# 98 tiles of 128 rows in place of 100 of 125 in a graph layer with thirty feed-forward steps

## The edit

Tiles have 128 rows, the last one 84 real rows. There are 98 of them: the first round has 18, and its fifth lane holds two tiles instead of four in each of its 30 steps. The messages of 20 tiles are made ahead of the loop instead of 22; the loop has the same 39 trips of two. The early stage has 119 steps instead of 130. The sums of the first round stay in `x_cur` and are not stored and loaded again, and transfers that were split at partition 112 go as one.

```diff
-R = 125
-TILES = N // R
+R = 128
+TILES = -(-N // R)
-ROUNDS = TILES // ROUND
+ROUNDS = -(-TILES // ROUND)
-PARTS = ((0, 112), (112, R))
-EARLY_G = 22
-EARLY_X = ROUND
+FIRST_ROUND = TILES - ROUND * (ROUNDS - 1)
+EARLY_G = FIRST_ROUND + 2
+EARLY_X = FIRST_ROUND
-EARLY_STEPS = LEAD + -(-MUL_EARLY // PER_STEP)
+EARLY_STEPS = LEAD + -(-MUL_EARLY // PER_STEP) + 1
-QUAD_STEP = (103, 104, 105, 106, 120)
-QUAD_RSTD = (306, 309, 312, 315, 351)
-NORM_LAG = (6, 6, 6, 6, 4)
-START_STEP = 110
-START_SHIFT, START_TRANSPOSE = 117, 121
-START_RSTD = (327, 330, 333)
-START_NORM = (339, 342)
+QUAD_STEP = (103, 104, 105, 106, 108)
+QUAD_RSTD = (310, 313, 316, 319, 328)
+NORM_LAG = (5, 5, 5, 5, 6)
+START_STEP = 109
+START_SHIFT, START_TRANSPOSE = 114, 116
+START_RSTD = (330, 333, 336)
+START_NORM = (337, 339)
+BY_ACT_HALF, BY_POOL_HALF = (0,), (1,)
+def unit_tiles(n):
+    return FIRST_ROUND % QT if n < TRIPS * SLOTS and n % QUADS == QUADS - 1 else QT
+def first_tile(r):
+    return 0 if r == 0 else FIRST_ROUND + (r - 1) * ROUND
...
             def load_x(r, u):
-                for p, e in PARTS:
-                    sp.dma_start(x_cur[p:e, bass.ds(u * 2 - 2, QT), :], rows(x1_d, r * ROUND + (u * 2 - 2), QT)[p:e]).then_inc(S("x_cur_loaded"), 16)
+                sp.dma_start(x_cur[:, bass.ds(u * 2 - 2, QT), :], rows(x1_d, first_tile(r) + (u * 2 - 2), QT)).then_inc(S("x_cur_loaded"), 16)
...
-            for q in range(QUADS):
-                sp.wait_ge(S("early_summed"), q + 1)
-                sp.dma_start(rows(x1_d, QT * q, QT), lane(x_cur, q)).then_inc(S("early_x_stored"), 16)
...
-                for t in tiles:
+                for t in tiles if unit_tiles(n) == QT else BY_POOL_HALF:
...
-                nc.scalar.activation(v_high[b][:], TR[:, :, 0:4 * R], ACT.Copy, bias=1.0).then_inc(S("transposed_copied"), 1)
+                banks = unit_tiles(n) // 2
+                nc.scalar.activation(v_high[b][:, 0:banks], TR[:, 0:banks, 0:4 * R], ACT.Copy, bias=1.0).then_inc(S("transposed_copied"), 1)
...
-            def quad_multiply(b, parts, done):
-                for t in range(QT):
+            def quad_multiply(b, tiles, parts, done):
+                for t in range(tiles):
```

More of the change, by code:

```diff
@@ L23 @@
 ROUND = QT * QUADS
-ROUNDS = TILES // ROUND
+ROUNDS = -(-TILES // ROUND)
 SLOTS = 3 * QUADS
 TRIPS = STEPS // 3
-PARTS = ((0, 112), (112, R))
-EARLY_G = 22
-EARLY_X = ROUND
+FIRST_ROUND = TILES - ROUND * (ROUNDS - 1)
+EARLY_G = FIRST_ROUND + 2
+EARLY_X = FIRST_ROUND
+assert FIRST_ROUND % 2 == 0 and ROUND - QT < FIRST_ROUND <= ROUND
 G_TRIPS = (TILES - EARLY_G) // 2
@@ L139, in gathered, with quad_tiles @@
     return f"gathered_odd{k}", gathers_of(j) * 16 * len(range(k * PER_STEP, min(KC, (k + 1) * PER_STEP)))
+def unit_tiles(n):
+    return FIRST_ROUND % QT if n < TRIPS * SLOTS and n % QUADS == QUADS - 1 else QT
+def quad_tiles(q):
+    return unit_tiles(q)
+def first_tile(r):
+    return 0 if r == 0 else FIRST_ROUND + (r - 1) * ROUND
 def build(nc, x, src, dst, ew, w_gnn, wq, wk_t, wv_t, wo_t, bo, gk, bk, gv, bv, ln_w, ln_b, wf_t, bf, out):
[L143 to L146 removed]
+    xn_d = nc.dram_tensor("xn_d", [TILES * R, D], F32).ap()
+    x1_d = nc.dram_tensor("x1_d", [TILES * R, D], F32).ap()
+    gen_d = nc.dram_tensor("gen_d", [TILES * R + R, D], F32).ap()
     def rows(t, tile, n=1):
@@ L313, in build, with lane, product @@
         K_ACC = [MM[0][:, 1, :], MM[1][:, 1, :]]
[L315 to L321, removed]
+        def lane(t, q, tiles):
+            return t[0:R, q * QT:q * QT + tiles, :]
+        def product(b, tiles):
+            return MM[b][0:R, 0:tiles // 2].rearrange("p k (t f) -> p (k t) f", f=D)
         dst_blocks = dst.rearrange("(b k) -> b k", k=BLOCK)
@@ L394, in g_uncovered @@
                 sp.wait_ge(S("messages_copied"), j)
-                row = sp.value_load(gen_row[0:1, j:j + 1], min_val=0, max_val=N - R)
+                row = sp.value_load(gen_row[0:1, j:j + 1], min_val=0, max_val=(TILES - 1) * R)
                 sp.dma_start(g_u[0:R], gen_d[bass.ds(row, R), :]).then_inc(S("g_uncovered_loaded"), 16)
@@ L412, in out_store @@
                 sp.wait_ge(S("out_ready"), r * QUADS + (q + 1))
-                for p, e in PARTS:
-                    sp.dma_start(rows(out, r * ROUND + QT * q, QT)[p:e], x_cur[p:e, q * QT:(q + 1) * QT, :]).then_inc(S("out_stored"), 16)
+                first, tiles = first_tile(r) + QT * q, unit_tiles(r * TRIPS * SLOTS + q)
+                whole = min(tiles, N // R - first)
+                sp.dma_start(rows(out, first, whole), lane(x_cur, q, whole)).then_inc(S("out_stored"), 16)
+                if whole < tiles:
+                    sp.dma_start(out[(first + whole) * R:N, :], x_cur[0:N % R, q * QT + whole, :]).then_inc(S("out_stored"), 16)
             def load_x(r, u):
-                sp.wait_ge(S("out_stored"), r * (32 * QUADS))
+                sp.wait_ge(S("out_stored"), r * (16 * QUADS))
                 sp.wait_ge(S("x_sum_stored"), r * (ROUND * 16))
-                for p, e in PARTS:
-                    sp.dma_start(x_cur[p:e, bass.ds(u * 2 - 2, QT), :], rows(x1_d, r * ROUND + (u * 2 - 2), QT)[p:e]).then_inc(S("x_cur_loaded"), 16)
+                sp.dma_start(x_cur[:, bass.ds(u * 2 - 2, QT), :], rows(x1_d, first_tile(r) + (u * 2 - 2), QT)).then_inc(S("x_cur_loaded"), 16)
             sp.wait_ge(S("offsets_ready"), 1)
@@ L442, in _ @@
                 g_load(j + 2)
[L443 to L447, removed]
+                if j < EARLY_X // 2:
+                    sp.dma_start(T[:, j * 2:j * 2 + 2, :], rows(xn_d, j * 2, 2)).then_inc(S("early_rows_loaded"), 16)
+                if j == EARLY_X // 2:
+                    g_inputs(EARLY_X, 1)
             x_load(0, None)
-            for q in range(QUADS):
-                sp.wait_ge(S("early_summed"), q + 1)
-                sp.dma_start(rows(x1_d, QT * q, QT), lane(x_cur, q)).then_inc(S("early_x_stored"), 16)
             g_inputs(EARLY_G - 1, EARLY_G - 1)
-            sp.wait_ge(S("early_x_stored"), 16 * QUADS)
             sp.wait_ge(S("early_normed"), QUADS)
             def f_trip(t, h, r, u, end, g, xx, last):
-                if h == 1:
+                if h == 1 and r > 0:
                     load_x(r, u)
@@ L561, in f_rstd @@
             def f_rstd(n, q):
-                rstd(rs[q][0:R], ve[q][0:R], QT, "variance", n + 1, "rstd")
+                tiles = unit_tiles(n)
+                rstd(rs[q][0:R, 0:tiles], ve[q][0:R, 0:tiles], tiles, "variance", n + 1, "rstd")
             def f_norm(n, q, tiles):
                 pool.wait_ge(S("shifts"), n + 1)
-                for t in tiles:
+                for t in tiles if unit_tiles(n) == QT else BY_POOL_HALF:
                     last = pool.tensor_scalar(T[0:R, q * QT + t, :], T[0:R, q * QT + t, :], rs[q][0:R, t:t + 1], sh[q][0:R, t:t + 1], ALU.mult, ALU.add)
@@ L620, in _ @@
         def _(act):
-            for p, e in PARTS:
+            for p, e in ((0, 112), (112, BLOCKS)):
                 act.dma_start(d_blk[p:e, :], dst_blocks[p:e]).then_inc(S("dst_loaded"), 16)
@@ L698, in early_norm @@
                 act.wait_ge(S("early_shifts"), q + 1)
-                for t in range(QT):
+                for t in range(quad_tiles(q)):
                     last = nc.scalar.activation(h_next[0:R, q * QT + t, :], x_cur[0:R, q * QT + t, :], ACT.Identity,
@@ L707, in early_copy, with tanh_first @@
                     act.wait_ge(S("early_multiplied"), q - 1)
-                nc.scalar.activation(v_full[q % 2][:], TR[:, :, 0:4 * R], ACT.Copy, bias=1.0).then_inc(S("early_copied"), 1)
+                nc.scalar.activation(v_full[q % 2][:, 0:quad_tiles(q) // 2], TR[:, 0:quad_tiles(q) // 2, 0:4 * R], ACT.Copy, bias=1.0).then_inc(S("early_copied"), 1)
             def tanh(n, q, b):
                 act.wait_ge(S("multiplied"), n + 1 - QUADS)
-                nc.scalar.activation(lane(T, q), product(b), ACT.Tanh).then_inc(S("tanh_done"), 1)
-            def tanh_first(q, ready, value, transposed):
+                nc.scalar.activation(lane(T, q, unit_tiles(n)), product(b, unit_tiles(n)), ACT.Tanh).then_inc(S("tanh_done"), 1)
+            def tanh_first(q, ready, value, transposed, tiles):
                 act.wait_ge(S(ready), value)
                 act.wait_ge(S(*transposed[:1]), transposed[1])
-                nc.scalar.activation(lane(T, q), lane(h_next, q), ACT.Tanh).then_inc(S("tanh_done"), 1)
+                nc.scalar.activation(lane(T, q, tiles), lane(h_next, q, tiles), ACT.Tanh).then_inc(S("tanh_done"), 1)
             def silu(n, q):
                 act.wait_ge(S("u_done"), n + 1)
-                nc.scalar.activation(lane(T, q), lane(T, q), ACT.Silu).then_inc(S("silu_done"), 1)
+                nc.scalar.activation(lane(T, q, unit_tiles(n)), lane(T, q, unit_tiles(n)), ACT.Silu).then_inc(S("silu_done"), 1)
             def norm(n, q, tiles):
                 act.wait_ge(S("shifts"), n + 1)
-                for t in tiles:
```

(55 more changed lines are left out.)

45 lines of the change are left out of this document (24 added, 21 removed).

## The program it belongs to

```python
xn = _layernorm(x, axis=-1)
x = x + _L0_gnn_ref(xn, edge_index, edge_weight, L0_gnn_weight) + _L0_mix_ref(xn[None], ...)[0]
x = x + _L0_ffn_ref(_layernorm(x, axis=-1)[None], L0_ffn_ln_w, L0_ffn_ln_b, L0_ffn_W, L0_ffn_b)[0]

def _L0_gnn_ref(input, edge_index, edge_weight, weight):
    support = input @ weight
    msgs = support[src] * edge_weight[:, None]
    return jax.nn.relu(jax.ops.segment_sum(msgs, dst, num_segments=N_NODES))

# _L0_mix_ref: linear attention, which the kernel folds into one 256x256 matrix (w_mix)

def _L0_ffn_ref(x, ln_w, ln_b, W, b):       # 30 steps, each on every row by itself
    def step(h, _):
        h = h + 0.01 * jnp.tanh(h)
        h = h * jax.nn.sigmoid(h)
        h = _layernorm(h, ln_w, ln_b)
        h = jnp.einsum('bsc,dc->bsd', h, W) + b
        return (h, None)
    x, _ = jax.lax.scan(step, x, None, length=30)
```

## The kernel as it stood

| | before |
|---|---|
| time, median | 4335.41 us |
| profiled execution: its own time, its span | 4332.87 us, 4330.8 us |
| PE busy | 4065.3 us (94%) |
| DVE busy | 3836.4 us (89%) |
| ACT busy | 3491.5 us (81%) |
| POOL busy | 3231.9 us (75%) |
| chain that ended last | PE 53%, DVE 30%, ACT 8%, issue 5% |
| transposes `TR<-ident,T`, L1373 | x6040, 272 ns |
| `v_high<-TR`, L735 | x750, 1008 ns |
| `v_low<-TR,v_high`, L1150 | x750, 1191 ns |
| gathers `gat_even`, L519 | x1513, 1003 ns |

### Profiler output for the unedited kernel

One profiled execution on the slowest core, in us unless ns is written; L12 is line 12 of the kernel. 1 busy time (PEld: TensorE's weight loads), 2 busy tenths in 40 slices (PEclk: granted clock), 3 DMA queues, 4 the chain that ended last, 5 costly groups with the idle time before them and its releaser, 6 DMA issues.

```text
span 4330.8 us, 84932 instructions
## 1 busy us (share of the span) xinstructions
PE 4065.3 (94%) x29620; PEld 3737.4 (86%) x29620; DVE 3836.4 (89%) x7400; ACT 3491.5 (81%) x5191; POOL 3231.9 (75%) x3713
## 2 busy tenths in 40 slices
PE   1799977999999999999999999999999999999999
PEld 0466656999999999999999999999999999899998
DVE  5577764999999999999999999999999999999998
ACT  5222224999999889999989999998999999999998
POOL 3666656888888888888888888888888887455554
PEclk8899988999999999999999999999999999999999
DMA  8544323222222322222232222223222222100000
GB/s 291 141 135 133 107 67 105 80 79 75 80 80 79 96 79 81 74 80 79 82 95 79 81 76 78 79 81 95 80 79 81 75 78 67 50 1 1 1 1 25
DMA packets 219601, 349.45 MB, mean 81 GB/s; under 512 B 77882, under 2 KB 155603, under 8 KB 219187
## 3 DMA queue, kind: packets, MB, share of 16 engines
q0 software_dynamic: 82496, 224.47, 18.1%
q1 hardware_dynamic: 120653, 87.06, 7.5%
q10 hardware_dynamic: 16038, 32.49, 2.4%
HBM read 304.96 MB, written 38.91 MB: 79 GB/s over the span
## 4 chain that ended last, share of the span: by engine, by line
PE 53%; DVE 30%; ACT 8%; issue 5%; another core or an unknown queue 1%; DMA 1%; POOL 1%; ACTq 0%; DVEq 0%; SPq 0%; POOLq 0%
PE MM L1381 27%; PE TR L1373 10%; PE AGG L1289 10%; DVE st L1114 8%; DVE v_low L1150 7%; DVE T L1137 6%; ACT T L722 3%; DVE hot L1027 3%; PE XB L1301 2%; DVE ve L1119 2%; ACT T L727 2%; ACT v_high L735 2%; PE MM L1331 2%; PE XB L1295 1%
## 5 line engine op out<-in xcount | busy, mean ns | idle before, releaser
L519 POOL DMA_INDIRECT gat_even<-xn_d,src_cur x1513 | 1517.4, 1003 | 436.1 <-issue 362.2
L1381 PE MATMUL MM<-w_high,v_high 128*125 128x256 f32 x6000 | 1746.6, 291 | 2.9 <-issue 2.9
L1381 PE MATMUL MM<-w_high,v_low 128*125 128x256 f32 x6000 | 1684.3, 281 | 2.3 <-issue 2.3
L1381 PE MATMUL MM<-w_low,v_high 128*125 128x256 f32 x6000 | 1680.7, 280 | 2.9 <-issue 2.9
L1381 PEld LDWEIGHTS MM<-w_low,v_high 128*125 128x125 f32 x6000 | 1116.1, 186 | 3.8 <-issue 3.8
L1381 PEld LDWEIGHTS MM<-w_high,v_high 128*125 128x125 f32 x6000 | 1116.5, 186 | 3.2 <-issue 3.2
L727 ACT ACTIVATE T<-T,sh,rs 125x256 f32<-125x256 f32 x2102 | 1109.3, 592 | 10.0 <-DVE sh L1124 10.0
L1381 PEld LDWEIGHTS MM<-w_high,v_low 128*125 128x125 f32 x6000 | 1113.1, 186 | 1.8 <-issue 1.8
L1114 DVE BATCH_NORM_STATS2 st<-T 125x6 f32<-125x512 f32 x1500 | 988.1, 701 | 134.5 <-ACT T L722 106.4
L735 ACT ACTIVATE v_high<-TR 128x1000 fp32r<-128x1000 f32 x750 | 756.3, 1008 | 240.5 <-PE TR L1373 164.1
L502 POOL TENSOR_TENSOR rs<-ve,minus_half 125x4 f32<-125x4 f32 x755 | 787.4, 1043 | 207.2 <-DVE ve L1119 202.2
(11 more groups left out here) (181 smaller groups left out, 2580.1 us busy)
## 6 DMA issues: line engine op xcount, KB each, us to landing
gat_even<-xn_d,src_cur POOLq DMA_INDIRECT x1513
a_x<-in_x SPq DMA_DIRECT2D x24, 512.0 KB, 6.4
xn_d<-a_x ACTq DMA_DIRECT2D x24, 512.0 KB, 5.4
x_cur<-x_d SPq DMA_DIRECT2D x25, 448.0 KB
out_rows<-x_cur SPq DMA_DIRECT2D x25, 448.0 KB
a_x<-xn_d ACTq DMA_DIRECT2D x20, 512.0 KB
g_x<-in_x SPq DMA_DIRECT2D x80, 125.0 KB
x_n<-xn_d SPq DMA_DIRECT2D x80, 125.0 KB
```

Of the source, the lines that this page charges most:

```text
L519: pool.indirect_dma_start(gat[gathered_in(j)][c][:], None, xn_d, bass.IndirectOffsetOnAxis(ap=src_cur[j % 2][:, c:c + 1], axis=0)).then_in ...
L1381: last = mm(MM[b][0:R, t // 2, t % 2 * D:(t % 2 + 1) * D], rows_, w, start=k == 0, stop=k == len(products) - 1)
```

## On the chip

Faster: a run takes 1.8% less time than it did.

The changed kernel takes 4259.35 us (median of 8 runs, 4252.73 to 4262.19), the kernel before 4335.24 us on the same chips. The ratio is 0.9823 (95% interval 0.9812 to 0.9833), so it is 76 us or 1.8% faster. Its profiled execution took 4254.07 us, with a span of 4252.2 us, 78.6 us less than before.

What follows compares the result with a forecast made beforehand. TensorE was taken to set the pace in rounds with messages (busy 397 of 400 us), a chain through TensorE, VectorE and ScalarE in the last; 4335 - 47 - 36 + 21 = 4273 us, range 4243 to 4303.

Steps and rivals of the forecast that it cites:

- 36 us less ahead of the loop: Ahead of the loop: two tiles of messages go, 34 gathers of 0.99 us, plus their stores and steps; 36 us saved.
- 47 us less by half lanes: First round's fifth lane: half the transposes and multiplies, 1.85 us in each of 30 slots, 55 us, of which 47 kept.
- 21 us more by wider tiles: Full slots: wider transposes and longer copies, one of them on the path, about 0.03 us in 720 slots, 21 us added.
- GpSimd's waits of 41.6 us: Ahead of the loop: GpSimd waits 41.6 us for variances, and this wait was claimed to stay.
- The discount: First round: half lanes no longer cover the next full lane's copy and low part, so 47 us kept of 55.
- The rival: Edges' bound: one tile 6% over the mean starts the loop of 1600 turns, over 20,000 us; chance of slower 0.05.

## Looking back

### Why the prediction was right in sum and wrong in its parts

The forecast of 4273 us had three terms: 36 us less ahead of the loop, 47 us less by half lanes, 21 us more by wider tiles. The traces have 65.4, 31.4 and 18.6 us (3.1 in round one, 15.5 behind it), 78.2 in all. The direction was right and the time fell within the range (4243 to 4303 us), but the sum was some 14 us short: 29 us too little in the first term, 16 too much in the second. That the sum came so near is in part luck, since the two errors offset each other.

**The main cause of the gain is the shorter line of GpSimd ahead of the loop.** Its timeline shows one line of work in order: gathers, and among them reciprocal deviations that wait for variances, with no gather started while one waits (31.6 us before, 25.1 after). The first variances come at 598 us before and 596 us after. Behind the first such wait stood 67 gathers before, and 29 after; at the 1.25 us from one gather to the next that is 47.5 us. A wait of 6.5 us for the fifth lane, which came at 674 us before, is gone as well. Both together are 54 us; measured, the last gather ahead of the loop starts at 702.3 us before and 644.6 us after, 57.7 us earlier. With 34 gathers added there, and no other work, the changed kernel took 39 us longer; with the deviations moved ahead of 14 gathers it took 21 us longer. So the start of the loop follows this line nearly one to one.

The prediction's step that failed here was the price of that term. It took a gather at its duration, 0.99 us, where the next one starts 1.25 us after it: the idle time put down to "issue" in the row that it read (10.0 us over 38 gathers) was the sign of it. And it took GpSimd's waits of 41.6 us in all as ones that stay, where 28.1 us are left, and counted only the gathers removed. What counts is the number of gathers behind the wait, 38 fewer: 34 that are gone, and 4 that the new step table put ahead of it.

The other 8 us ahead of the loop stand between that last gather and the loop's first low part, 13.1 us before and 5.5 us after. There the kernel before crawls: its matmuls start up to 2.8 us apart with nothing waited for (8.1 us idle among the first multiplies), and ScalarE's copy comes 11.6 us after the end of the transposes that it copies (0.1 us in the changed kernel). Both were seen again, the copy 5 and 9 us late, in a second profiled execution of it and in one without its stores, and the changed kernel doesn't have them. The stores that the change removed were the suspect, and they aren't the cause: the kernel before took the same time without them (ratio 1.0001), and the changed kernel with them was not slower. What causes it is open. No step of the prediction spoke of it.

**Half lanes.** The prediction halved TensorE's work in 30 slots (55 us) and took off 8 us for work that is no longer covered. With four tiles put back into that lane, round one took 31.4 us longer, 1.05 us for a slot instead of 1.85. The mechanism was right: with four tiles for TensorE alone and two for the others, 28.5 of the 31.4 us were lost, so TensorE sets the slot. The discount was the step that was mis-sized, 8 where about 24 was due. A half slot gives the full lane behind it 1.5 us less of cover for its norm, copy and low part, and these took 0.59 us a tile, 1.0 and 1.2 us. With half lanes TensorE stood 22 us before its transposes for them in 710 us; with full lanes 1 us.

**Wider tiles.** The prediction took them at 0.03 us more for each of 720 slots, 21 us. With tiles of 125 rows the changed kernel was 15.5 us faster, and its rounds two to five took 2855.1 us, as before the change (2854.7), where 128 rows take 2870.1. In the last round, where no data move for 139 slots, 128 rows take 0.027 us more for each, so it is the width and not the transfers that came whole with it. Round one with full lanes takes 3.1 us longer at 128 rows than at 125. In one full slot the transposes went from 0.77 to 0.80 us and the 24 multiplies from 2.93 to 2.95; over all slots of rounds two to five the mean is 0.026 us more. The prediction had left the multiplies out, since they stream 256 columns either way. Their weight loads went from 186 to 191 ns. The Trainium skill, page "TensorE: Matmul & The Clock Gate", section "LDWEIGHTS (loading the stationary operand)", says that a load takes as long as its columns are many, at 1.2 a nanosecond, and its section "Back-to-back issue gap" that load and multiply together set the distance. By that 3 columns more are an estimated 2.5 ns for a load; the trace has 5 ns for the load, and under 1 ns for the distance. So the trace agrees with the rule's direction; the size is not the rule's, and little of it reaches the distance.

**The rival.** The prediction's way to a slower kernel, that one tile might hold more than 2176 edges and start the loop of 1600 turns, priced at over 20,000 us, did not come: the time alone, 4259 us, rules it out.

### What to carry to other kernels

Where an engine's timeline shows its work in order, a wait in it splits the line: what is worth removing is the work behind the last wait whose end others set, priced from start to start and not by the duration of one. And moving such a wait forward can lengthen the waits behind it. A lane of half the size can give back less than half of the busiest engine's work (here 1.05 us of 1.85), because the next full lane's chain through the other engines loses its cover; compare that chain with the shortest slot, not the mean one. And a large change should be cut into stages of the trace before its sum is believed: here 29 us too little in one stage and 16 us too much in another gave a range that held.

### What the runs showed of the hardware that was not expected

Gathers on GpSimd of 0.95 us each start 1.25 us apart, with 0.30 us between them in which nothing is waited for. That gap is over a fifth of each gather's share of the line.

At the entry into the loop of the kernel before, SyncE (from 691 us) and TensorE (from 704 to 714 us) start their instructions 0.7 to 2.8 us apart with nothing waited for, and ScalarE's copy of finished transposes comes 5 to 12 us late, while GpSimd goes on at 1.25 us a gather up to 711 us. From the last attention tile to the loop's first low part that program takes 153.2 to 154.3 us in three profiled executions, one of them without its five stores. No run isolated its cause.
